# Wide weights of a state-space scan stage: one transfer of 2 MB each, or four pieces in successive slots

**Profile.** One profiled execution on the slowest core, in us unless ns is written; L12 is line 12 of the kernel. 1 busy time (PEld: TensorE's weight loads), 2 busy tenths in 40 slices (PEclk: granted clock), 3 DMA queues, 4 the chain that ended last, 5 costly groups with the idle time before them and its releaser, 6 DMA issues.

```text
span 3807.3 us, 36220 instructions
## 1 busy us (share of the span) xinstructions
PE 3292.6 (86%) x12362; PEld 1708.2 (45%) x12362; DVE 2557.9 (67%) x3208; ACT 1963.5 (52%) x3386; POOL 1899.3 (50%) x1163
## 2 busy tenths in 40 slices
PE   7899999999999997777988887888888888888867
PEld 3344444444444443444544544544444544444543
DVE  3253535344444434787897897997997997987974
ACT  2234433343434333655765764764765774775642
POOL 0122221212121212767676776786786776776672
PEclk9999999999999999789999998998998999999978
DMA  5101010110101021214334333423433332333231
GB/s 179 69 1 47 1 47 1 47 43 5 48 1 47 1 78 32 63 52 114 86 105 111 100 101 101 130 75 102 128 85 114 107 111 89 105 114 94 67 100 45
DMA packets 117880, 280.37 MB, mean 74 GB/s; under 512 B 11889, under 2 KB 12001, under 8 KB 114626
## 3 DMA queue, kind: packets, MB, share of 16 engines
q1 hardware_dynamic: 101314, 226.73, 17.6%
q0 software_dynamic: 13824, 50.34, 7.0%
q10 hardware_dynamic: 2560, 0.98, 0.1%
HBM read 193.85 MB, written 33.83 MB: 60 GB/s over the span
## 4 chain that ended last, share of the span: by engine, by line
PE 21%; DVE 14%; issue 8%; DMA 6%; POOL 5%; ACT 5%; SPq 0%; POOLq 0%; DVEq 0%; ACTq 0%
PE bank L1563 9%; DVE HS L1437 6%; DVE acc L1446 5%; PE bank L1578 5%; POOL HS L1174 4%; PE bank L1649 3%; PE bank L1664 2%; DMA acc<-terms 2%; DMA brep<-b_d 2%; DMA comb<-ot_d 2%; DVE U L1471 2%; ACT bank L1266 1%; PE bank L1647 1%; POOL DU L1189 1%; PE bank L1587 1%
## 5 line engine op out<-in xcount | busy, mean ns | idle before, releaser
L1174 POOL TENSOR_TENSOR HS<-DU,brep 128x1024 f32<-128x1024 f32 x512 | 1229.4, 2413 | 508.3 <-PE bank L1578 445.0
L1437 DVE TENSOR_TENSOR_SCAN HS<-bank,HS 128x1024 f32<-128x1024 f32 x512 | 1164.0, 2280 | 190.4 <-ACT bank L1266 168.6
L1578 PE MATMUL bank<-ident,HS 128*128 128x128 f32 x4096 | 628.4, 298 | 310.7 <-DVE acc L1446 238.7
L354 POOL TENSOR_TENSOR PR<-PR,rrec 128x512 f32<-128x512 f32 x256 | 260.0, 1039 | 1160.5 <-DVE rrec L612 1160.5
L1266 ACT ACTIVATE bank<-delta,aneg 128x511 f32<-128x511 f32 x1024 | 660.2, 683 | 280.3 <-DVE HS L1437 279.5
L1578 PEld LDWEIGHTS bank<-ident,HS 128*128 128x128 f32 x4096 | 503.1, 152 | 595.1 <-DVE HS L1437 297.1
L1446 DVE SCALAR_TENSOR_TENSOR acc<-bank,C,acc 128x512 f32<-128x512 f32 x768 | 534.1, 736 | 97.5 <-PE bank L1578 61.9
L1563 PE MATMUL bank<-XM,w_l 128*128 128x512 f32 x1024 | 494.0, 627 | 29.0 <-DVE U L1471 15.0
L441 ACT ACTIVATE PR<-bank,nsmax 128x512 f32<-128x512 f32 x256 | 173.4, 682 | 373.2 <-DVE nsmax L608 373.2
L714 PE MATMUL bank<-w_l,NT 128*128 128x512 f32 x768 | 344.7, 597 | 4.9 <-ACT NT L393 4.9
L1563 PEld LDWEIGHTS bank<-XM,w_l 128*128 128x128 f32 x1024 | 193.5, 200 | 240.3 <-issue 200.3
(11 more groups left out here) (173 smaller groups left out, 3893.1 us busy)
## 6 DMA issues: line engine op xcount, KB each, us to landing
brep<-b_d SPq DMA_DIRECT2D x256, 256.0 KB, 3.4
acc<-terms POOLq DMA_DIRECT2D x96, 512.0 KB, 5.2
w_l<-in_L_cond_W_in SPq DMA_DIRECT2D x14, 2048.0 KB, 9.0
w_l<-in_L_cond_W_full SPq DMA_DIRECT2D x8, 2048.0 KB, 10.3
w_l<-in_L_cond_W_out SPq DMA_DIRECT2D x7, 2048.0 KB, 11.0
X<-in_x SPq DMA_DIRECT2D x8, 1024.0 KB, 5.2
x_d<-X SPq DMA_DIRECT2D x8, 1024.0 KB, 4.7
xm_d<-XM SPq DMA_DIRECT2D x8, 1024.0 KB, 3.9
```

The source lines that it names most:

```text
L354: nc.gpsimd.tensor_tensor(p, p, rrec[:, hp % 2, t, e:e + 1].to_broadcast([P, T]), ALU.mult).then_inc(pnorm, 1)
L1174: nc.gpsimd.tensor_tensor(HS[:, u % DEEP], DU[:, chunks(j, s), :], brep[:, m % 3, :].unsqueeze(1).to_broadcast([P, UC, T]), ALU.mult).then ...
L1437: nc.vector.tensor_tensor_scan(h, dA[:, u % 2].rearrange("p i t -> p (i t)"), h, 0.0, ALU.mult, ALU.add).then_inc(scanned, 1)
L1578: last = nc.tensor.transpose(y_bank[t % 2][:, i * P:(i + 1) * P], h, ident[:])
```

**Starting point.**

| | before |
|---|---|
| time of the profiled execution | 3809.16 us |
| its span | 3807.3 us |
| TensorE busy | 3292.6 us, 86% |
| VectorE busy | 2557.9 us, 67% |
| ScalarE busy | 1963.5 us, 52% |
| GpSimd busy | 1899.3 us, 50% |
| mean granted TensorE clock | 0.939 |
| B row, issue to landing, median | 3.4 us |
| W_in half / W_full / W_out, issue to landing, median | 9.0 / 10.3 / 11.0 us |
| accumulate of terms into acc, issue to landing, median | 5.2 us |

**Task.**

```python
ada = silu(c) @ W_ada + b_ada;  shift, scale, gate = split(ada, 3)
xm = ln(x) * (1 + scale) + shift
attn_out = attention(xm, Wqkv, bqkv, Wproj, bproj)          # 8 heads
xr, z = split(xm @ W_in)                                    # 512 -> 2 x 1024
u = silu(causal_conv(xr, W_conv) + b_conv)                  # 4 taps
dt, Bm, Cm = split(u @ W_x)                                 # 64, 16, 16
delta = softplus(dt @ W_dt + b_dt)
h[t] = exp(delta[t] * A) * h[t-1] + (delta[t] * u[t]) * Bm[t]   # 1024 x 16 states
y = (sum over states of h * Cm + u * D_param) * silu(z)
ssm_out = y @ W_out
full = silu(ln(concat(ssm_out, attn_out)) @ W_full + b_full)
return x + gate * full
```

**Modification.** Each wide weight is cut along its contraction chunks into four transfers. The first is issued in the slot of the old single transfer, the others in the three slots after it; all tables of slots stay as they are. A piece is 512 KB (W_proj: 256 KB). TensorE waits for all four pieces before its first product with the weight. Between the stages the pieces go back to back.

```diff
+PIECES = 4
...
-        def load_wide(eng, name):
+        def load_wide(eng, name, j):
+
             src = {"xr": a["L1_cond_W_in"][:, 0:DI], "z": a["L1_cond_W_in"][:, DI:2 * DI],
                    "out": a["L1_cond_W_out"], "full": a["L1_cond_W_full"], "proj": a["L1_cond_Wproj"]}[name]
-            eng.dma_start(wide[name], src.rearrange("(c p) n -> p c n", p=P)).then_inc(arrived[name], 16)
+            n = src.shape[0] // P // PIECES
+            c = slice(j * n, (j + 1) * n)
+            eng.dma_start(wide[name][:, c, :], src.rearrange("(c p) n -> p c n", p=P)[:, c, :]).then_inc(arrived[name], 16)
...
-                load_wide(sp, "xr")
-                load_wide(sp, "z")
+                for name in ("xr", "z"):
+                    for j in range(PIECES):
+                        load_wide(sp, name, j)
...
-                def weights(name, *key):
-                    sp.wait_ge(ring.full, ring.at(*key))
-                    load_wide(sp, name)
+                def weights(name, j, *key):
+                    if j in range(PIECES):
+                        sp.wait_ge(ring.full, ring.at(*key))
+                        load_wide(sp, name, j)
...
                 def tail(p, s):
-                    if s == of(p, SP_FULL, 0):
-                        weights("full", p, "p3")
+                    weights("full", s - of(p, SP_FULL, 0), p, "p3")
...
-                            if b + 1 < B and s == SP_XR:
-                                weights("xr", p, "o3")
+                            if b + 1 < B:
+                                weights("xr", s - SP_XR, p, "o3")
...
                             front(n, s)
-                            if s == SP_OUT:
-                                weights("out", n, "xr7")
-                            if p is not None and s == SP_Z:
-                                weights("z", p, "f3")
+                            weights("out", s - SP_OUT, n, "xr7")
+                            if p is not None:
+                                weights("z", s - SP_Z, p, "f3")
                         if p is not None:
                             tail(p, s + SLOTS)
                         if s == SP_GATE:
                             load_gate(b)
                         if s == (SP_OT if n is not None else SP_OT_END):
                             load_heads(b)
-                        if s == (SP_PROJ if n is not None else SP_PROJ_END):
-                            weights("proj", *((n, "z7") if n is not None else (p, "f3")))
+                        weights("proj", s - (SP_PROJ if n is not None else SP_PROJ_END), *((n, "z7") if n is not None else (p, "f3")))
...
-                                pe.wait_ge(arrived["proj"], (b + 1) * 16)
+                                pe.wait_ge(arrived["proj"], (b + 1) * PIECES * 16)
```

More of the change, by code:

```diff
@@ L1593, in gates @@
                             if c == 0:
-                                pe.wait_ge(arrived["z"], max(n, 1) * 16)
+                                pe.wait_ge(arrived["z"], max(n, 1) * PIECES * 16)
                             ring.wait_free(pe, n, f"z{c}")
@@ L1605, in front @@
                                 pe.wait_ge(xm_in, (n + 1) * 16)
-                                pe.wait_ge(arrived["xr"], max(n, 1) * 16)
+                                pe.wait_ge(arrived["xr"], max(n, 1) * PIECES * 16)
                             ring.wait_free(pe, n, f"xr{c}")
@@ L1658, in tail @@
                             if t == 0:
-                                pe.wait_ge(arrived["out"], min(p + 1, B - 1) * 16)
+                                pe.wait_ge(arrived["out"], min(p + 1, B - 1) * PIECES * 16)
                             ring.wait_free(pe, p, f"o{t}")
@@ L1677, in tail @@
                             if t == 0:
-                                pe.wait_ge(arrived["full"], (p + 1) * 16)
+                                pe.wait_ge(arrived["full"], (p + 1) * PIECES * 16)
                             ring.wait_free(pe, p, f"f{t}")
```

**Predicted.** In the scan stage the cost was taken as what queues behind weights, counting only VectorE's idle time. 3813 minus 25 (VectorE's waits) plus 10 (W_proj) gave about 3798 us; predicted 3799 us, between 3780 and 3818.

**After the run.** New time over old: 0.9945, so faster.

| | before | after |
|---|---|---|
| median | 3813.27 us (5 runs, 3806.51 to 3815.28) | 3791.99 us (5 runs, 3784.09 to 3794.34) |
| ratio to before | | 0.9945, 95% interval 0.993 to 0.9959 |
| profiled execution, span | 3809.16 us, 3807.3 us | 3791.99 us, 3790.1 us |
| mean granted TensorE clock | 0.939 | 0.938 |
| VectorE, GpSimd busy | 2557.9, 1899.3 us | 2558.5, 1899.4 us |

The change makes the kernel 21 us faster. Busy times stay as they were, so the time came out of waits. The lines of after that answer to rows 1, 2 and 3 follow.

The account below looks back on a forecast made before the run.

Parts of the forecast that it names:

- main cause: SyncE's queue, scan stage: weights arrive early but delay what stands behind; the B row after W_out takes 11.08 us, median 3.4.
- The row lands 5.5 us earlier, and GpSimd's wait falls by 40 us: B row behind W_out: 512 KB ahead leaves a quarter of about 7.7 us delay; GpSimd's wait falls over 7 batches.
- A gain of 25 us from VectorE's waits: Scan stage: most of VectorE's 21.1 us wait for GpSimd and perhaps a quarter of 34.8 us for accumulates go.
- A cost of 10 us at W_proj: Attention projection: two W_proj pieces go behind the attention output; TensorE starts about 1.5 us later in each of 7 batches.
- The other weights do nothing: z pieces, needed at slot 10, should just arrive; the x-half and W_full keep their slack; no term in the sum.
- the strongest way to a slower kernel: Last W_proj piece, slot 28, lands 4 us late per batch (28 us), row gains only 12: 3829 us; slower given 0.17.

**Why the prediction was right.**

**Direction, range and main cause: right.** The forecast was 3799 us (3780 to 3818), the kernel took 3791.99 us against 3813.27 us. The main cause of the gain is what stands ahead of a B row in SyncE's queue. Once per batch SyncE waits for the x_dbl product, and when it comes back, two B rows are overdue. Before, all 2 MB of W_out went ahead of them: the first row landed after 11.0 to 11.9 us, and GpSimd idled 63.4 us for it in 7 batches. With W_out in pieces 512 KB go ahead, the row lands after 7.3 to 8.8 us, and GpSimd idles 40.5 us at this place. With W_out alone in pieces the kernel took 3783.23 us beside 3814.89 us before. With W_out left whole but issued after the two rows it took 3773.04 us. With everything in pieces but W_out it took 3823.03 us.

By the Trainium skill, "DMA: Bandwidth & Descriptors", section "Queues, rings and completion order", each DMA engine consumes the descriptors of one issuing engine's ring in ring order. The trace agrees: in one batch the same row with nothing but the small store of the B part ahead of it let GpSimd go on 4.76 us after that store, and with 2 MB ahead 12.00 us after it.

**The row lands 5.5 us earlier, and GpSimd's wait falls by 40 us: wrong in size.** The prediction put the row's delay at 7.7 us (11.08 minus 3.4) and took a quarter of it for a quarter of the bytes. The first row took 2.3 to 4.0 us less in the seven batches, 3.3 us in the mean (11.3 to 8.0 us), and GpSimd's idle time at this place fell by some 23 us. (The profile names the row for only 16.7 us after; where TensorE's release of a buffer came up to 0.13 us behind the row, it names that.) What the step left out is a transfer from another queue: GpSimd issues an accumulate of 512 KB 0.4 us before W_out, and it took 7.0 to 7.3 us after. With W_out alone in pieces the accumulate went after the first piece in three batches; the row then took 5.0 to 5.2 us, which is 1.5 to 1.7 us over the median of 3.5 us and near the quarter of 7.7 us (1.9 us) that was forecast, and in the four others it took 7.0 to 8.2 us. No run moved the accumulate by itself, so this rests on the batches of one trace, and on one batch with W_out left whole behind the rows: there the second row took 4.77 us where the accumulate came late and 7.9 to 8.7 us in the six others.

The chain of after goes through this row in three batches, and through the accumulate in others (start us, us, what):

```profile
2018.22 8.69 DMA brep<-b_d
...
2293.92 7.00 DMA acc<-terms
...
2568.36 7.37 DMA brep<-b_d
...
3114.03 8.30 DMA brep<-b_d
```

**A gain of 25 us from VectorE's waits: right way, and near by two errors that offset.** The rule behind it was that GpSimd runs ahead, so not all its idle time is time of the kernel, and what counts is what VectorE idled. But the sum took only the waits that bear GpSimd's name (21.1 us) and a quarter of those for the accumulate, and so gave 25 us for 40 us of GpSimd's idle time. Measured from the store of the B part to the first transfer of W_proj, the change made the seven batches 21.5 us shorter in all for some 23 us of it: less of the wait went than was forecast, and it was worth more. W_out alone in pieces gave 31.7 us (24.8 to 34.7 us by its interval), of which that stretch has 3.7 us in the mean of 7 batches, 26 us. In one batch, all of VectorE's idle time in that stretch fell, from 11.9 to 6.3 us, as much as the stretch itself (49.2 to 43.5 us). VectorE by line in this stretch, before and then after (busy and mean | idle before, by releaser):

```profile
L1437 DVE TENSOR_TENSOR_SCAN HS<-bank,HS 128x1024 f32<-128x1024 f32 x12 | 27.4, 2280 | 3.8 <-ACT bank L1266 2.4 <-POOL HS L1174 1.4
L1446 DVE SCALAR_TENSOR_TENSOR acc<-bank,C,acc 128x512 f32<-128x512 f32 x18 | 12.5, 737 | 8.1 <-DMA acc<-terms 4.7 <-PE bank L1578 3.4
```

```profile
L1440 DVE TENSOR_TENSOR_SCAN HS<-bank,HS 128x1024 f32<-128x1024 f32 x12 | 27.3, 2280 | 3.1 <-ACT bank L1269 3.1
L1449 DVE SCALAR_TENSOR_TENSOR acc<-bank,C,acc 128x512 f32<-128x512 f32 x18 | 12.6, 738 | 3.2 <-PE bank L1581 1.8 <-DMA acc<-terms 1.3
```

Only 1.4 us of the 5.6 us had GpSimd's name. Most of the rest (4.7 to 1.3 us) was the wait for accumulates that GpSimd itself issues: a late GpSimd issues them late, the next one 23.7 us after the store before and 20.3 us after it now.

**A cost of 10 us at W_proj: right.** Two pieces of W_proj now go behind the attention output, and TensorE needs all of them. Its wait ahead of the projection grew from 14.5 to 23.1 us in 7 waits, and in each of them its first product starts 0.1 us after the last piece has landed. With W_proj alone in pieces the kernel took 3823.19 us, 8.3 us more than before (4 to 11 us by its interval).

**The other weights do nothing: right.** They were said to arrive in time either way. With both halves of W_in and W_full in pieces beside W_proj the kernel took 3823.03 us, and with W_proj alone 3823.19 us; a few us would not show. The loss that was named as the strongest way to a slower kernel, a last piece of W_proj 4 us late in each batch, came to 1.2 us per batch.

**What to carry to other kernels.**

When an issuing engine has just come out of a long wait, its table of slots no longer spaces its transfers: everything overdue goes out at once, in program order. Put the small transfer that is needed next ahead of the large one that is needed late; that gave 41.8 us here (33.6 to 43.5 us by its interval) without splitting anything, where splitting every weight gave 21. Splitting a transfer is a way to reorder, and it works both ways: the last piece of W_proj fell behind another megabyte and its reader waited longer. To price the delay of an engine that runs ahead, take all idle time of the engine that sets the pace in that stretch, for the late engine's own transfers carry part of it under another name. Look at the other queues as well before scaling a delay by the bytes ahead in one, and add up an engine's idle time at the place of the wait whatever name it has.

**What was not expected of the hardware.**

A transfer from another engine's queue counted beside the bytes ahead in the row's own. A row of 256 KB behind 512 KB of W_out took 7.0 to 8.8 us in the eleven batches (change in full, and W_out alone in pieces) in which GpSimd's accumulate of 512 KB had been issued 0.4 us before the weight, and 5.0 to 5.2 us in the three in which it was issued 0.3 us after it. Rows have a median of 3.5 us; behind the full 2 MB, always with the accumulate issued before, the first row took 11.0 to 11.9 us. So the delay did not shrink in proportion to the bytes ahead in its queue. Less than a microsecond in the order of two issues on different engines went with some 2 to 3 us of landing; no run moved the accumulate by itself, and why it weighs so much is not shown.
